# Layer 0's encoder: one fp32 product against three products of split fp32r operands

### What does this kernel compute?

```python
spikes_enc = jax.nn.sigmoid(inputs_embeds @ enc_W + enc_b)     # (1250, 1024) @ (1024, 256)
flat = spikes_enc.reshape(b * s, H)
cont = flat @ s2c_W + s2c_b                                    # 64 wide
logits = jnp.tanh(cont @ rW1 + rb1) @ rW2 + rb2                # 8 experts, the best 2 are mixed
...
h = jax.nn.relu(jnp.einsum('nm,emh->enh', cont, We1) + be1[:, None, :])
expert_out = jnp.einsum('enh,ehm->enm', h, We2) + be2[:, None, :]
...
spikes_moe = jax.nn.sigmoid(output_flat @ c2s_W + c2s_b)
decoded = jax.nn.sigmoid(spikes_moe @ dec_W + dec_b)           # 1024 wide, then layer norm, then x +
```

### Which lines change?

The encoder's features and weights are both split as those of the graph product are: ScalarE rounds to fp32r, VectorE subtracts, and each of the 16 products becomes three. The weights are split once, before the first pair. The turned features no longer go through Y's two banks twice but through four banks (Y and TR). `xT2_high` lies on the memory of `hT` (the experts' first results), `xT2_low` on that of `xn1`; buffers of the next layer's early work move accordingly. The diff, cut:

```diff
-        xn1 = sb(nc, ctx, "xn1", [P, 2, D])
         turned_at = aligned_base(nc)
         xT1 = [sb(nc, ctx, n, [128, KD, PAIR], F32R) for n in ("xT1_high", "xT1_low")]
+        xn1_at = aligned_base(nc)
+        xn1 = sb(nc, ctx, "xn1", [P, 2, D])
...
-        xT2 = sb(nc, ctx, "xT2", [128, KD, PAIR])
+        xT2 = [nc.alloc_sbuf_tensor_at(n, [128, KD, PAIR], F32R, offset=at)
+               for n, at in (("xT2_high", hT_at), ("xT2_low", xn1_at))]
...
-            encW = sb(nc, freed, "encW", [128, KD, H1])
+            enc_at = aligned_base(nc)
+            encW = [sb(nc, freed, n, [128, KD, H1], F32R) for n in ("encW_low", "encW_high")][::-1]
+            enc_raw = nc.alloc_sbuf_tensor_at("enc_raw", [128, KD, H1], F32, offset=enc_at)
...
+        def xn2_bank(j):
+            return (*Y, *TR)[j]
...
                 if meanwhile is not None:
                     meanwhile()
+                if k == 1 and not isinstance(p, int):
+                    wait_at(dve, f_ready, 12 * p - 11)
...
             def evacuate_xn2(p):
 
-                wait_at(dve, f_ready, 12 * p + 1)
                 for j in range(4):
-                    wait_at(dve, tr_ready[1], 4 * p + j + 1)
-                    dve.tensor_copy(xT2[:, 2 * j:2 * j + 2, :].rearrange("p a n -> p (a n)"),
-                                    Y[j % 2][:, 0:2 * PAIR]).then_inc(tr_free[1], 1)
+                    high, low = (t[:, 2 * j:2 * j + 2, :].rearrange("p a n -> p (a n)") for t in xT2)
+                    wait_at(dve, xn2_high, 4 * p + j + 1)
+                    dve.tensor_tensor(low, xn2_bank(j)[:, 0:2 * PAIR], high.bitcast(F32), ALU.subtract
+                                      ).then_inc(tr_free[1], 1)
...
+                    if part == 2:
+                        dve.wait_ge(split_high, 1)
+                        dve.tensor_tensor(encW[1][:, :, :], enc_raw[:, :, :], encW[0][:, :, :].bitcast(F32), ALU.subtract
+                                          ).then_inc(weights_split, 1)
...
-                    if j >= 2 or (k == 1 and not is_first(p)):
-                        wait_at(pe, tr_free[k - 1], 4 * p + j - 1)
-                    bank = (TR, Y)[k - 1][j % 2]
+                    if k == 1 and (j >= 2 or not is_first(p)):
+                        wait_at(pe, tr_free[0], 4 * p + j - 1)
+                    if k == 2 and j >= 2:
+                        wait_at(pe, tr_free[0], min(4 * p + 8, 4 * PAIRS) if isinstance(p, int) else 4 * p + 8)
+                    bank = TR[j % 2] if k == 1 else xn2_bank(j)
...
                         if c == 0 and k % 2 == 0:
                             wait_at(pe, tr_free[1], 4 * p + k // 2 + 1)
-                        ins = pe.matmul(f[:, PAIR * c:PAIR * c + PAIR], encW[:, k, 128 * c:128 * c + 128], xT2[:, k, :],
-                                        start=(k == 0), stop=(k == KD - 1))
+                        for i, (a, b) in enumerate(PARTS):
+                            ins = pe.matmul(f[:, PAIR * c:PAIR * c + PAIR], encW[b][:, k, 128 * c:128 * c + 128],
+                                            xT2[a][:, k, :], start=(k == 0 and i == 0), stop=(k == KD - 1 and i == 2))
...
+            def round_xn2(p):
+
+                for j in range(4):
+                    wait_at(act, tr_ready[1], 4 * p + j + 1)
+                    act.activation(xT2[0][:, 2 * j:2 * j + 2, :].rearrange("p a n -> p (a n)"),
+                                   xn2_bank(j)[:, 0:2 * PAIR], ACT.Identity).then_inc(xn2_high, 1)
...
                 act.wait_ge(consts, 2)
+                act.wait_ge(w_in, 16 * LOADS)
+                act.activation(encW[0][:, :, :], enc_raw[:, :, :], ACT.Identity).then_inc(split_high, 1)
+                round_xn1(1)
                 for sem in ct_out:
                     act.wait_ge(sem, 16 * (CHUNKS // 2) + 16)
-                round_xn1(1)
+                round_xn2(0)
...
                     act.activation(at, at, ACT.Sigmoid).then_inc(dec_done, 1)
+                    if part == 2 and n is not None:
+                        round_xn2(n)
```

More of the change, by code:

```diff
@@ L162, in build_and_layer0 @@
         dec = sb(nc, ctx, "dec", [P, 2, D])
-        hT = sb(nc, ctx, "hT", [128, EX, PAIR])
+        hT_at = aligned_base(nc)
+        hT = sb(nc, ctx, "hT", [128, 2 * D])[:, 0:EX * PAIR].rearrange("p (e n) -> p e n", e=EX)
         xn2 = sb(nc, ctx, "xn2", [P, 2, D])
-        xT2 = sb(nc, ctx, "xT2", [128, KD, PAIR])
+        xT2 = [nc.alloc_sbuf_tensor_at(n, [128, KD, PAIR], F32R, offset=at)
+               for n, at in (("xT2_high", hT_at), ("xT2_low", xn1_at))]
         flatT = sb(nc, ctx, "flatT", [128, 2, PAIR])
@@ L204, in build_and_layer0 @@
         CT = nc.alloc_sbuf_tensor_at("CT", [P, CHUNKS, TILES, 128], I16, offset=room_at + CT_AT)
-        early = [nc.alloc_sbuf_tensor_at(f"early{n}", [P, AHEAD_TILES, 128], F32R, offset=room_at + EARLY_AT + 4096 * n)
-                 for n in range(4)]
+        early = [nc.alloc_sbuf_tensor_at(f"early{n}", [P, AHEAD_TILES, 128], F32R, offset=at)
+                 for n, at in enumerate((room_at + EARLY_AT, hT_at, room_at + EARLY_AT + 4096, hT_at + 4096))]
         early_high, early_low = early[0:2], early[2:4]
@@ L210, in build_and_layer0 @@
         ahead_value = nc.alloc_sbuf_tensor_at("ahead_value", [P, TILES, 128], F32, offset=room_at + W1H_AT + 2 * STAGE)
-        assert EARLY_AT + 4 * 4096 <= turned_at + 2 * 4 * KD * PAIR - room_at
+        assert EARLY_AT + 2 * 4096 <= turned_at + 2 * 4 * KD * PAIR - room_at
         mixed, moe, moeT, spikT = dec[:, :, 0:EX * M1], dec[:, :, EX * M1:EX * M1 + M1], contT, flatT
@@ L242, in build_and_layer0 @@
         CT_PIECES, BY_ACT = (0, 3, 6, TILES), 6
-        xn1_high = sems(nc, ctx, "xn1_high")[0]
+        xn1_high, xn2_high, split_high, weights_split = sems(
+            nc, ctx, "xn1_high", "xn2_high", "split_high", "weights_split")
         tr_ready = sems(nc, ctx, "xn1_in_banks", "xn2_in_banks")
@@ L311, in row @@
                 return v.rearrange("(a n) -> a n", a=1).broadcast_to([P, n])
-            load(encW[:, :, :], enc_W.rearrange("(k p) m -> p k m", p=128))
+            load(enc_raw[:, :, :], enc_W.rearrange("(k p) m -> p k m", p=128))
             load(encb[:, :], enc_b.rearrange("(c p) -> p c", p=128), True)
@@ L949, in keep_busy @@
                     for _ in range(n):
-                        pe.matmul(Y[0][:, 0:256], encW[:, 0, 0:128], decW[:, 0, 0:256], start=True, stop=True)
+                        pe.matmul(Y[0][:, 0:256], decW[:, 0, 0:128], decW[:, 0, 0:256], start=True, stop=True)
             def use(p, u):
@@ L997, in body @@
                 pe.wait_ge(w_in, 16 * LOADS)
+                pe.wait_ge(weights_split, 1)
                 f = use(p, 0)
```

### What did one profiled run look like?

The page is one execution under the profiler, slowest core; times in us unless marked ns, Lnnn a source line. Parts: engine busy times, 40 slices in busy tenths (PEclk is TensorE's granted clock), DMA queues, the critical chain, the costliest instruction groups (busy, mean ns, idle before and its releaser), DMA issues. The chain is left out here.

```text
span 868.1 us, 13326 instructions
## 1 busy us (share of the span) xinstructions
PE 774.6 (89%) x4049; PEld 586.1 (68%) x4050; DVE 600.9 (69%) x1197; ACT 314.2 (36%) x496; POOL 180.5 (21%) x185
## 2 busy tenths in 40 slices
PE   3888788889999999999999999999999499998397
PEld 1444344357776777867686878877777399898275
DVE  8999989872457668494667442557998765948664
ACT  0999889421123212122156545220000131334210
POOL 0244334313322303230210020002444000400000
PEclk9999998999999999999989999999999799999599
DMA  1455555453300000000120014030000001000033
GB/s 40 86 83 102 118 101 82 64 146 92 114 1 0 0 0 0 0 1 0 51 98 0 1 37 182 1 145 1 0 0 0 1 17 58 1 2 1 1 117 118
DMA packets 24168, 40.42 MB, mean 47 GB/s; under 512 B 7532, under 2 KB 14281, under 8 KB 24127
## 3 DMA queue, kind: packets, MB, share of 16 engines
q1 hardware_dynamic: 19105, 26.17, 8.9%
q0 software_dynamic: 3072, 8.39, 7.2%
q10 hardware_dynamic: 1950, 5.33, 1.9%
HBM read 23.18 MB, written 8.33 MB: 36 GB/s over the span
## 5 line engine op out<-in xcount | busy, mean ns | idle before, releaser
L847 PE MATMUL B<-right,left 125*128 (+2 forms) x417 | 91.4, 357 | 20.1 <-DVE right L518 11.5
L394 POOL DMA_DIRECT2D totals<-block_out x64 | 56.3, 1028 | 113.0 <-DMA totals<-block_out 68.1
L847 PEld LDWEIGHTS B<-right,left 125*128 (+1 forms) x417 | 37.7, 100 | 57.7 <-issue 26.4
L518 DVE TENSOR_SCALAR right<-iota_h,record 125x1250 f16 (+1 forms) x139 | 75.3, 542 | 0.0
L611 DVE TENSOR_TENSOR X<-Y,X 125x512 f32 (+1 forms) x20 | 13.8, 691 | 77.1 <-PE Y L940 75.9
L940 PE MATMUL Y<-WT_high,xT_high 128*125 128x512 f32 x160 | 65.9, 412 | 0.0
L940 PE MATMUL Y<-WT_low,xT_high 128*125 128x512 f32 x160 | 63.0, 394 | 0.0
L940 PE MATMUL Y<-WT_high,xT_low 128*125 128x512 f32 x160 | 62.9, 393 | 0.0
L366 POOL TENSOR_TENSOR rstd<-veps,mhalf 125x2 f32<-125x2 f32 x20 | 19.8, 992 | 199.6 <-DVE veps L581 199.5
L847 PE MATMUL B<-right_odd,left_odd 125*128 125x512 bf16 (+1 forms) x192 | 41.1, 350 | 12.8 <-ACT block_out L1138 10.9
L1131 ACT ACTIVATE counts<-B 32x1250 f32<-32x1250 f32 x32 | 38.6, 1207 | 10.8 <-PE B L871 5.6
(11 more groups left out here) (291 smaller groups left out, 2022.3 us busy)
## 6 DMA issues: line engine op xcount, KB each, us to landing
totals<-block_out POOLq DMA_DIRECT2D x64, 128.0 KB, 4.1
out<-X SPq DMA_DIRECT2D x20, 250.0 KB
w1raw<-in_L_gnn_W SPq DMA_DIRECT2D x4, 1024.0 KB, 9.4
ct_dram<-ct_stage ACTq DMA_DIRECT2D x10, 312.5 KB
X<-in_x SPq DMA_DIRECT2D x6, 500.0 KB
X<-in_x ACTq DMA_DIRECT2D x4, 500.0 KB
CT<-ct_dram SPq DMA_DIRECT2D x2, 937.5 KB
GU<-in_L_ffn_w_gate SPq DMA_DIRECT2D x1, 1536.0 KB, 6.7
```

What stands on the lines that cost most here:

```text
L394: pool.dma_start(totals[lanes, par], block_out[32 * part - 32:32 * part, q], accum_op=ALU.add).then_inc(added_up[par][q], 16)
L518: return dve.tensor_scalar(right[odd][:, slot, :].rearrange("p a d -> p (a d)"), iota_h[0:P, 0:N], record[:, bass.ds(t, 1), 1:2].rearrange ...
L847: ins = pe.matmul(out[:, at:at + size], lhs, right[odd][:, slot, at:at + size].rearrange("p a d -> p (a d)"), start=start, stop=stop)
```

### How long did it take before?

| | |
|---|---|
| median of 3 runs | 870.28 us |
| the profiled execution | 869.93 us, span 868.1 us |
| TensorE (PE) busy | 774.6 us, 89% of the span |
| VectorE (DVE) busy | 600.9 us, 69% |
| ScalarE (ACT) busy | 314.2 us, 36% |
| encoder products (line 1003) | 160 records, 225.4 to 446 us of the span |
| copies into xT2 (line 634) | 20 of 668 ns |

### What was expected?

TensorE was taken to bound layer 0; cheaper encoder products (about 0.95 us) and the vanished bank wait (0.67 us) gave about 1.65 us of a pair, 8.3 us of five, hence 862.0 us, range 858.5 to 866.0.

### Faster or slower?

The edit saved 0.95% of the run time.

The changed kernel takes 861.79 us (median of 8 runs, 859.36 to 864.17) against 869.36 us for the kernel before beside it (8 runs, 866.98 to 872.68). The ratio is 0.9905 with a 95% interval of 0.9886 to 0.9925, that is 8.3 us less, 6.5 to 9.9 us. The two medians are 7.6 us apart, inside that interval.

The account below looks back on a forecast made before the run.

Parts of the forecast that it names:

- TensorE as what sets the pace: Layer 0: TensorE, busy 51.25 of a pair's 52.00 us, sets the time; shortening its work shortens the kernel.
- the two terms of that sum: Per pair: about 0.95 us from cheaper encoder products and 0.67 us from the vanished bank wait, together about 1.65 us.
- The products: Encoder: 48 fp32r products at 0.117 us take 5.6 us instead of 6.58, removing about 0.95 us of a pair.
- The turning: Turning the encoder's features: four banks remove TensorE's 0.67 us wait for VectorE's copies between second and third bank.
- little waiting is left: Encoder start: first bank whole near 329.1, just when the turning of four banks ends, so TensorE hardly waits.
- VectorE kept ahead of the products: Encoder: each further bank costs VectorE 0.63 us while TensorE works 0.7 us on one.
- The strongest way to the other side: Encoder products held to weight loads, about 0.19 us each: 48 need 9 us, kernel near 879 us; slower by over 0.5%: 0.03.
- Splitting the weights: First graph product: some 2 us on each of ScalarE and VectorE falls where both wait.
- a later stage: Behind the pairs: the later stages were expected to move forward as a whole.

### Why the prediction came out nearly right

862.0 us was forecast and 861.79 us measured. The cause of the gain is TensorE's shortened work at the encoder of each of the five pairs, in two parts that were each shown by themselves: the products are cheaper, and their features no longer wait in the turning. In the traces, from the first pair's turning to the experts of the last pair, the changed kernel took 8.1 us less than the kernel before. With only the four banks added to the kernel before it took 4.45 us less. With the changed kernel's products turned back into fp32 ones, 5.84 us of its 8.1 us were lost, and with its turning put back on two banks 4.88 us. The two parts together (4.45 and 5.84) are 2.2 us more than 8.1: the split takes that back at the start of the encoder. With fp32 products behind the split on four banks the pairs took 2.18 us more than with fp32 products behind plain copies on four banks.

- TensorE as what sets the pace: right. It is busy 50.12 of a pair's 50.63 us afterwards (51.42 of 52.26 before), so what it no longer does or waits for comes off the time. 1.63 us of a pair and 8.1 us over five were seen, 1.65 and 8.3 forecast (the two terms of that sum, 0.95 and 0.67, make 1.62).
- The products: 0.95 us of a pair were forecast. The 48 products take 5.65 us where 16 fp32 ones took 6.58, so 0.93. A tail was missed: the first product behind fp32 ones holds TensorE 0.42 us and not 0.23, and these 0.19 us go too. Turning the products back cost 1.17 us of a pair. In the last pair, where one more fp32 product follows instead, the 16 took 6.77 us by themselves, so the 0.19 us are best read as a part of them. The tail counted, one fp32 product is (6.58 + 0.19) / 16 = 0.42 us and one fp32r product 5.65 / 48 = 0.118 us, a ratio of 3.6, and three products save 16% here. The Trainium skill (FP8 and Floating Point Precision, TensorE Precision Notes) says that true fp32 goes through the array in four passes. By that, and with one pass for an fp32r product, three would save a quarter, which is an estimate; the trace's ratio comes near four but stays under it.
- The turning: mis-sized. 0.67 us, the idle time printed ahead of the third bank, was forecast. With the four banks alone a pair became 0.97 us shorter. The forecast took 1.02 us, a row's own duration, as the time of eight turned blocks, but they start 0.85 us apart, so the 0.67 us of idle time were 0.84 us of delay. And it missed a second, shorter wait between the third and the fourth bank, which stood inside a row of eight that was 1.20 us long. Sixteen blocks now end 1.71 us after the start, not 2.04.
- That "little waiting is left" at the start of the encoder: this step missed. The forecast had the first bank whole 1.96 us after the turning began, just as the turning would end. But the turning ends at 1.71 us, and the encoder starts at 2.21 us, not at 1.71 as with plain copies through four banks: 0.5 us of a pair. The chain is ScalarE's rounding (it starts at 0.69 us), VectorE's wait of 0.42 us for it, the subtraction, and TensorE's wait of 0.34 us. Once started, VectorE kept ahead of the products, as forecast.
- So the turning was worth 0.3 us more than forecast, the tail 0.2 us, and the start took 0.5 us back; the sum held because these cancelled. That part is luck, and so is an error of only 0.2 us: the interval of the gain is 3.4 us wide, and the kernel before was 0.9 us faster beside the changed one (869.36 us) than in the runs that the forecast started from (870.28).
- The strongest way to the other side, products held to their weight loads at 0.19 us each, did not come: the loads do take 0.19 us each, but they overlapped with the products, and 48 took 5.65 us, not 9.
- Splitting the weights was to cost nothing: right. 1.92 us of ScalarE and 2.28 us of VectorE fell into the first graph product, and from its start to the first pair's turning it is 32.44 us, where it was 32.45. Nor did a later stage give the gain back: from the next layer's first early product to the end the two profiles have 398.6 us (469.5 to 868.1) and 397.0 us (463.9 to 860.9).

### What carries over to other kernels?

Where TensorE sets the pace, an fp32 product can be replaced by three fp32r ones (high by high, low by high and high by low; low by low is left out). Here, with 128x128 weights and 250 columns, that saved a sixth of its time, while the two other engines had room for the rounding and the subtraction. The wait for that split can take much of it back: the cheaper products are worth 5.8 us here, and with two banks for the turning 3.2 us were left. Count a step from start to start of neighbouring rows, not by a row's own duration or by the idle time printed ahead of it: here 0.67 us of printed idle time were 0.84 us of delay, and a second wait was hidden in a row. Ask of an added engine not only how much work it brings, but how late it makes the first operand.

### What was not expected of the hardware?

One stretch of the last pair changes its length with the granted clock, and in these profiles its length does not sort by the parts of the change: from the experts' second products to the next layer's first early product it takes 21.33 us before, 21.48 after and 21.47 with two banks, but 19.82 us with the four banks alone and with the fp32 products in the changed kernel. The window rows of the kernel before, of the changed one and of the four banks alone:

```profile
448.17:469.50 21.33, 21.27 (x76) 15.61 (x77) 13.23 (x30) 14.87 (x25) 0.00 (x0) 0.77 0.07 24
```

```profile
442.40:463.88 21.48, 21.41 (x76) 15.51 (x77) 13.21 (x30) 14.86 (x25) 0.00 (x0) 0.76 0.09 32
```

```profile
443.68:463.50 19.82, 19.75 (x76) 14.04 (x77) 13.22 (x30) 14.87 (x25) 0.00 (x0) 0.83 0.09 30
```

TensorE does the same records in all three (76), at a mean granted clock of 0.77, 0.76 and 0.83 of full speed, and length times clock is 16.3 to 16.5 us in each. The clock is at the lower of its two levels (0.50, which is 1.2 GHz) from 448.2 to 458.0 us in the kernel before, from 443.4 to 453.3 in the changed one, but only from 445.8 to 452.3 with the four banks alone; behind that it is full again (2.4 GHz). Just ahead of the stretch TensorE waits for ScalarE twice, about 0.17 and 0.27 us, in all three. So the 1.5 us follow the clock, and the comparisons above end where this stretch starts. Why the clock stays low longer in one kernel than in another is not shown, and whether a given kernel tends to one length or the other was not tried, with one profile of each.
